# Constants of a multilevel attention made during the experts, and one far product for four heads

## The diff under test

A new class holds the attention's constant tiles. The zeroing is issued on GpSimd after the experts' probabilities are there, the small constants on VectorE at the beginning of the experts, and the counts on VectorE between the two halves of the experts' tokens. The attention's stage no longer makes or waits for them. In the mixes the four far products of a block become one with 128 output columns. `vx` holds four 128-column blocks per tile and half; each head's columns are non-zero only in the rows of its own pooled keys, as before.

```diff
+    def small(self, dve, g, s_own):
+        dve.wait_ge(g.early.sem["mla_first"], 48)
+        dve.wait_ge(g.early.sem["mla"], 9 * 16)
+        dve.tensor_scalar(self.bqs[:], g.early.tiles["mla_bqk"][:, 0:self.GROUPS], self.DH ** -0.5, None, ALU.mult)
+        dve.tensor_copy(self.mask16[:, 0], g.early.tiles["mla_maskadd"][:])
+        dve.tensor_copy(self.ident16[:], g.ident[:])
+        dve.tensor_reduce(self.own4[:], g.ident[:].rearrange("p (h d) -> p h d", h=self.HG), AX.X, ALU.add).then_inc(s_own, 1)
+
+    def zeros(self, pool, s_zero):
+        pool.memset(self.vx[:], 0.0).then_inc(s_zero, 1)
+        pool.memset(self.vw[:], 0.0).then_inc(s_zero, 1)
+        pool.memset(self.xsum[:], 0.0).then_inc(s_zero, 1)
...
+    def counts(self, dve, g, s_own, s_zero):
+        dve.wait_ge(s_own, 1)
+        dve.wait_ge(s_zero, 1)
...
+        for w in range(2):
+            for s in range(TB):
+                dve.tensor_scalar(self.vx[:, s, w, :, :, self.DH], own, count[:, w:w + 1], None, ALU.mult)
+                dve.tensor_scalar(self.vx[:, s, w, :, :, self.DH + 1], own, present[:, 2 * s + w:2 * s + w + 1], None, ALU.mult)
...
@@ route_and_experts
             def _(pool):
+                pool.wait_ge(s_prob, 1)
+                g.multi.zeros(pool, s_zero)
...
                 dve.memset(ones16[:], 1.0).then_inc(s_const, 1)
+                g.multi.small(dve, g, s_own)
                 dve.wait_ge(s_in, 48)
...
                 norm.offsets(dve, 0)
+                g.multi.counts(dve, g, s_own, s_zero)
@@ multilevel_attention
-                pool.memset(xsum[:], 0.0).then_inc(s_set, 1)
                 pool.memset(k[:, :, 0:NEAR], 0.0).then_inc(s_set, 1)
-                pool.memset(vx[:], 0.0).then_inc(s_set, 1)
-                pool.memset(vw[:], 0.0).then_inc(s_set, 1)
...
-                            for h in range(HG):
-                                pe.matmul(p_o[h * PAD:(h + 1) * PAD, cols], vx[:, j, w, group, h, :], pT[:, 4, cols], start=True, stop=False)
+                            pe.matmul(p_o[:, cols], vx[:, j, w, group].rearrange("p h e -> p (h e)"), pT[:, 4, cols], start=True, stop=False)
                             for h in range(HG):
                                 mm = pe.matmul(p_o[h * PAD:(h + 1) * PAD, cols], vw[:, slot(j), w, group * HG + h, :], pT[:, h, cols],
...
-                pe.wait_ge(s_set, 6)
-                pe.wait_ge(s_const, CONST)
+                pe.wait_ge(s_set, 1)
```

More of the change, by code:

```diff
@@ L1191, in _, with __init__, sb @@
                            .then_inc(s_res[s], 1)
+class Multi:
+    HEADS, DH, GROUPS, HG, PAD, EXTRA, NEAR, OPENS = 16, 8, 4, 4, 32, 40, 64, 2
+    def __init__(self, nc, ctx):
+        def sb(name, shape, dt=F32):
+            return ctx.enter_context(nc.sbuf_tensor(f"mla_{name}", shape, dt))
+        self.vx = sb("vx", [P, TB, 2, self.GROUPS, self.HG, self.PAD])
+        self.vw = sb("vw", [P, 3, 2, self.HEADS, self.PAD])
+        self.xsum = sb("xsum", [P, TB, self.EXTRA])
+        self.own4 = sb("own4", [P, self.HG])
+        self.mask16 = sb("mask16", [P, 1, 2 * self.NEAR], BF16)
+        self.ident16 = sb("ident16", [P, P], BF16)
+        self.bqs = sb("bqs", [P, self.GROUPS])
+    def small(self, dve, g, s_own):
[6 more added lines that the diff above has]
+    def zeros(self, pool, s_zero):
+        DH, NEAR = self.DH, self.NEAR
+        pool.memset(self.vx[:], 0.0).then_inc(s_zero, 1)
+        pool.memset(self.vw[:], 0.0).then_inc(s_zero, 1)
+        pool.memset(self.xsum[:], 0.0).then_inc(s_zero, 1)
+        pool.wait_ge(s_zero, 2)
+        pool.memset(self.vw[:, :, :, :, DH:DH + 2], 1.0).then_inc(s_zero, 1)
+        pool.wait_ge(s_zero, 4)
+        pool.memset(self.vw[0:NEAR, self.OPENS, 0, :, DH + 1:DH + 2], 0.0).then_inc(s_zero, 1)
+    def counts(self, dve, g, s_own, s_zero):
+        dve.wait_ge(s_own, 1)
+        dve.wait_ge(s_zero, 1)
+        count, present = g.early.tiles["mla_count"], g.early.tiles["mla_present"]
+        own = self.own4[:].unsqueeze(1).to_broadcast([P, self.GROUPS, self.HG])
+        for w in range(2):
+            for s in range(TB):
+                dve.tensor_scalar(self.vx[:, s, w, :, :, self.DH], own, count[:, w:w + 1], None, ALU.mult)
+                dve.tensor_scalar(self.vx[:, s, w, :, :, self.DH + 1], own, present[:, 2 * s + w:2 * s + w + 1], None, ALU.mult)
 EXPERTS, EXPERT_HID = 8, 512
@@ L1242, in route_and_experts @@
         s_out, s_first = ph.two("out"), ph.sem("first")
+        s_zero, s_own = ph.sem("zero"), ph.sem("own")
         with nc.Block() as block:
@@ L1468, in multilevel_attention @@
         bqk = g.early.tiles["mla_bqk"]
-        bqs = ph.sb("bqs", [P, GROUPS])
+        bqs = g.multi.bqs
         bv = g.early.tiles["mla_bv"]
@@ L1473, in multilevel_attention @@
         s_first, s_in = g.early.sem["mla_first"], g.early.sem["mla"]
-        present = g.early.tiles["mla_present"]
         mean_of = g.early.tiles["mla_mean_of"]
[L1476 to L1480, removed]
+        mask16, ident16, own4 = g.multi.mask16, g.multi.ident16, g.multi.own4
         by8 = ph.sb("by8", [P, 128])
@@ L1484, in multilevel_attention @@
         by64 = ph.sb("by64", [P, 16])
-        xsum = ph.sb("xsum", [P, TB, EXTRA])
+        xsum = g.multi.xsum
         xmean = ph.sb("xmean", [P, TB, EXTRA])
@@ L1492, in multilevel_attention @@
         kx = ph.sb("kx", [P, 2, GROUPS, HG, EXTRA])
-        vw = ph.sb("vw", [P, 3, 2, HEADS, PAD])
-        vx = ph.sb("vx", [P, TB, 2, GROUPS, HG, PAD])
+        vw, vx = g.multi.vw, g.multi.vx
         top = ph.sb("top", [P, GROUPS, HG, 5])
@@ L1509, in multilevel_attention @@
         p_o = ph.ps("o", [P, CH])
-        s_set, s_const, s_pool, s_xe, s_xr = (ph.sem(n) for n in ("set", "const", "pool", "xe", "xr"))
+        s_set, s_pool, s_xe, s_xr = (ph.sem(n) for n in ("set", "pool", "xe", "xr"))
         s_bias = ph.sem("bias")
@@ L1517, in multilevel_attention @@
         EARLY = GROUPS
-        CONST = 6
         CHUNK = 12 * EXTRA
         CHUNKS = [(group, lo, min(TB * EXTRA, lo + CHUNK)) for lo in range(0, TB * EXTRA, CHUNK) for group in range(GROUPS)]
-        OPENS = 2
+        OPENS = g.multi.OPENS
         ITEMS_OF = {0: (0, 1, 2), 1: (3, 4, 5), 2: (6, 7)}
@@ L1840, in _ @@
                 act.wait_ge(s_first, 48)
-                act.wait_ge(s_const, 1)
                 for item in range(ITEMS):
@@ L1845, in _ @@
                     keep_pooled_keys(None, "K", chunk)
-                act.wait_ge(s_set, 6)
                 keep_values(None, "V", 0, slot(0))
@@ L1955, in _ @@
                 dve.wait_ge(s_first, 48)
-                dve.tensor_scalar(bqs[:], bqk[:, 0:GROUPS], SCALE, None, ALU.mult).then_inc(s_const, 1)
                 dve.wait_ge(s_in, INS * 16)
-                dve.wait_ge(s_set, 1)
                 pooled()
[L1960 to L1970, removed]
                 for last in (EARLY - 2, EARLY - 1):
@@ L3195, in transformer @@
             layer_norm(nc, g)
+            multi = ExitStack()
+            g.multi = Multi(nc, multi)
             with (nc.sbuf_tensor("expert_w1", [P, EXPERTS, EXPERT_HID], F32) as g.expert_w1,
@@ L3201, in transformer @@
             multilevel_attention(nc, g)
+            multi.close()
             layer_norm(nc, g)
```

## What the kernel has to compute

```python
def _pool(x, s):                       # mean over s tokens
    return x.reshape(bh, n // s, s, d).mean(axis=2)
def _mla(q, k, v, m, p, L):            # m = 64, p = 8, L = 4
    ...
    Kls, Vls = [k], [v]
    for l in range(L):
        Kls.append(_pool(k, m * 2**l // p)); Vls.append(_pool(v, m * 2**l // p))
    # near: each query against 64 keys of its own and the previous block of 64
    # far: for each level, each query against the 8 pooled keys of the previous block of m * 2**(l-1)
    mn = maxes.min(axis=-1)            # the smallest of the levels' maxima
    exps = [jnp.exp(A - mn) for A in As]
    # weights: scales[l] * exps[l] / sum, near product plus one far product per level
    out = einsum(C0, Vwin) + sum(einsum(Cs[l], Vprev[l]))
return o @ W_proj + b_proj
```

## Where the time went without the edit

| | |
|---|---|
| time, median of 3 runs | 1409.05 us (1407.57 to 1413.51) |
| profiled execution | 1417.13 us, span 1415.3 us on its slowest core |
| spans of the 8 cores | 1389.8 to 1415.3 us |
| PE / DVE / ACT / POOL busy | 84% / 69% / 55% / 36% |
| end of the experts, 470 to 553.5 us: PE, DVE, ACT, POOL busy | 79.33, 26.39, 30.08, 2.58 us |
| start of the attention, 553.5 to 596 us: the same | 34.08, 29.35, 14.94, 16.40 us, granted clock 0.76 |
| its rounds and the start of the next stage, 596 to 713 us | 85.38, 69.31, 53.33, 10.05 us, granted clock 0.87 |

### Profiler output for the unedited kernel

How to read it: one execution, slowest core, us unless ns; L and a number is a source line. 1 busy time by engine, 2 the same in 40 slices (tenths; PEclk the granted TensorE clock), 3 DMA queues, 4 the chain that set the end, 5 groups by cost and what they waited for, 6 DMA issues and landing times. The chain is left out here.

```text
span 1415.3 us, 39130 instructions; the slowest of 8 cores (1389.8 to 1415.3 us)
## 1 busy us (share of the span) xinstructions
PE 1186.7 (84%) x15647; PEld 820.0 (58%) x15647; DVE 973.3 (69%) x2047; ACT 783.0 (55%) x1297; POOL 502.5 (36%) x420
## 2 busy tenths in 40 slices
PE   5999999994849998788575779989888899898984
PEld 3566666663526775566343456666666666566663
DVE  2788888884357425666344778888888778778862
ACT  2788888883313433355322456666756666566662
POOL 0000000002100003100104877777777767776740
PEclk7899999997768999799676899999999999999996
DMA  5400000001300000000200224333333333333220
GB/s 165 114 19 20 20 20 19 20 12 33 103 3 1 1 0 1 1 3 3 87 17 1 56 70 101 78 87 97 88 95 81 91 79 88 84 86 78 65 66 14
DMA packets 70805, 73.17 MB, mean 52 GB/s; under 512 B 25867, under 2 KB 44577, under 8 KB 70370
## 3 DMA queue, kind: packets, MB, share of 16 engines
q1 hardware_dynamic: 70626, 70.68, 19.4%
HBM read 34.39 MB, written 2.95 MB: 26 GB/s over the span
## 5 line engine op out<-in xcount | busy, mean ns | idle before, releaser
L3092 POOL TENSOR_TENSOR loc_rot<-loc_rot,loc_part 128x512 f32<-128x512 f32 x120 | 153.7, 1282 | 140.7 <-DVE loc_part L2805 140.7
L2623 PE MATMUL loc_p_w<-local_wqkv,loc_sT 128*128 128x512 f32 x360 | 195.6, 628 | 3.7 <-DVE loc_part L2805 2.2
L634 DVE CUSTOM_DVE_ANT_0 att_biased<-att_p_s,time_bias 128x1024 f32<-128x1024 f32 x128 | 156.3, 1222 | 43.5 <-ACT att_probs L684 28.3
L3100 POOL TENSOR_TENSOR loc_rnorm<-loc_floor,minus_half 128x16 f32<-128x16 f32 x60 | 173.6, 2906 | 0.2
L684 ACT ACTIVATE att_probs<-att_biased,att_least 128x1024 f32<-128x1024 f32 x128 | 147.5, 1152 | 46.6 <-DVE att_least L634 42.6
L575 PE MATMUL att_p_t<-ident,att_probs 128*128 128x128 f32 x1024 | 142.6, 277 | 6.8 <-DVE att_pT L642 5.4
L2803 DVE TENSOR_TENSOR loc_rot<-loc_p_w,local_table 128x512 f32<-128x512 f32 x120 | 82.6, 689 | 92.0 <-ACT loc_square L2964 78.4
L575 PEld LDWEIGHTS att_p_t<-ident,att_probs 128*128 128x128 f32 x1024 | 118.3, 142 | 43.2 <-issue 15.8
L2964 ACT ACTIVATE loc_square<-loc_p_w 128x512 f32<-128x512 f32 x120 | 69.3, 606 | 93.9 <-PE loc_p_w L2623 93.9
L721 POOL COPY att_v<-v_all 128x64 f32<-128x64 f32 x16 | 3.8, 238 | 272.0 <-PE att_p_o L587 272.0
L642 DVE COPY att_pT<-att_p_t 128x512 f32<-128x512 f32 x128 | 87.8, 686 | 3.0 <-PE att_p_t L575 3.0
(11 more groups left out here) (426 smaller groups left out, 2548.2 us busy)
## 6 DMA issues: line engine op xcount, KB each, us to landing
loc_vw<-loc_v SPq DMA_DIRECT2D x478, 64.0 KB, 2.0
local_wqkv<-in_L_ffn_Wqkv SPq DMA_DIRECT2D x36, 256.0 KB, 3.9
local_wo<-in_L_ffn_Wo SPq DMA_DIRECT2D x6, 512.0 KB, 4.2
q_pair<-q_terms SPq DMA_DIRECT2D x48, 48.0 KB
k_pair<-k_terms SPq DMA_DIRECT2D x48, 48.0 KB
local_w<-in_L_ffn_W1p SPq DMA_DIRECT2D x6, 384.0 KB, 3.3
prj_xT<-in_L_attn_xT SPq DMA_DIRECT2D x2, 1024.0 KB, 9.4
expert_w<-in_L_ffn_w SPq DMA_DIRECT2D x1, 2048.0 KB, 10.7
```

The lines of the kernel that those rows point to most:

```text
L634: dve.tensor_tensor_reduce(biased[:, t % 2, :], p_s[t % 2][:], g.time_bias[:, TB - 1 - t:TB - 1 - t + SEQ], 1.0, -NEG, ALU.add, ALU.min, l ...
L2623: pe.matmul(p_w[n % 2][:], sT[:, step % 2, 0:P], ly.wqkv[:, side(step), m * CH:(m + 1) * CH], start=True, stop=True)\
L3092: pool.tensor_tensor(rot[:, m], rot[:, m], part[:, m], ALU.add).then_inc(s_add, 1)
L3100: pool.tensor_tensor(rnorm[:, half], floor_[:, half], g.minus_half[:, 0:LOCAL_HEADS], ALU.pow).then_inc(s_pow, 1)
```

## Measured

The kernel now needs 1.6% more time.

The changed kernel took 1431.95 us in the median of 4 runs (1430.81 to 1435.24), the kernel before 1408.53 us (1407.57 to 1413.51). The ratio is 1.0158, 95% interval 1.0134 to 1.0182: slower by 23 us. Here and in the experiments, executions in which the cores of one die showed a lower granted clock and ran longer are left out.

What follows compares the result with a forecast made beforehand. It took the attention's start, where a product waits for the counts, and the mixes ScalarE waits for to set the time: 1409 - 7.5 + 13.5 = 1415 us, between 1403 and 1423.

Steps and rivals of the forecast that it cites:

- Moving the work into the experts costs nothing there: Experts: the small work moved there counts as nothing, since VectorE and GpSimd are mostly idle (26.4 and 2.6 of 83.5 us).
- The start gets 7 to 8 us shorter: Attention's start: no wait for the counts, minus 5.6 us, and fewer cold products, an estimated 2 us more.
- One product streams as much as four side by side, so it saves nothing: Mixes: one product for four heads streams the same 64 columns twice, so no streaming time is saved.
- Each change between whole and quarter arrays costs, 0.22 us for a pair, seven pairs more in a mix: Mixes: seven more changes each direction, 7 x 0.22 = 1.5 us a mix, perhaps 1.9 with unhidden weight loads.
- The price back to the whole array: Mixes, quarter to whole: next product starts 0.25 us after the block before, where 0.12 would do; 0.13 us lost.
- The price from whole to quarter arrays: Mixes: four 128-column products should take 0.45 us, the next starts after 0.54; 0.09 us lost.
- All of it is exposed: Mixes: ScalarE starts only when a mix ends and the exponentials follow in order, so the whole lengthening counts.
- the second term: Mixes: eight of them get longer through array changes and unhidden weight loads, plus 12 to 15 us in all.
- The rival: Mixes: weights load under quarter products, changes cost nothing, only the start's gain remains, 1401 us; faster by over 0.5% had 0.16.

## Review

### Why the prediction was right in direction and wrong in size

The main cause of the 23 us is that a wide product on the whole array stands between near products on quarter arrays in each of a mix's eight blocks: in most part TensorE's changes between the two, in a smaller part the wide product itself. With the product alone in the kernel it was 29.3 us slower (ratio 1.0207, 1.0182 to 1.0233), with the moved constants alone 8.3 us faster (0.9941, 0.9918 to 0.9963). ScalarE's wait for a mix grew from 2.15 to 5.12 us, and for the last one, which ran in part (before) or all (after) at half clock, from 3.05 to 8.15.

- *Moving the work into the experts costs nothing there.* Right as far as can be told: with the constants alone the time fell by about what the start gains, and the attention behind the experts started at 551.2 us in the mean of the cores, 550.3 before, in the changed kernel at 549.6.
- *The start gets 7 to 8 us shorter: 5.6 us of waiting and an estimated 2 us of cold clock.* Right: to the first mix 8.3 us in the mean of the cores (9.4 on the slowest), and 8.3 us in the time with the constants alone.
- *One product streams as much as four side by side, so it saves nothing.* Right, but it stopped there. It charged at most 0.4 us a mix for weight loads that 64 columns don't hide. Measured: with all wide products of a mix in a row, ahead of all near ones, the far part took 1.90 us and ScalarE waited 3.17 us instead of 2.15. The loads of the 16 wide instructions were 0.111 us apart, 0.22 us a product of two, where the eight narrow instructions that do the same on four quarter arrays took 0.11 us together. In the same trace, whole-array instructions with 128 streamed columns took 0.116 us each. Halving the columns gained nothing, which fits a limit at the load of 128 weight columns. The term was 1.02 us a mix and not up to 0.4, 8 us in all and not up to 3; about 0.9 of it is the product and 0.12 the one change that this order still has inside the mix. The trace shows the spacing; that the load sets it is argued. The Trainium skill, TensorE: Matmul & The Clock Gate, section LDWEIGHTS (loading the stationary operand), has the time of a weight load go with its columns P, P / 1.2 ns: for 128 columns an estimate of 107 ns. That agrees with the 111 ns between the 16 loads (1.86 us from the first to the end of the last, that one 0.19), which ran at a granted clock of 1.00. At a granted clock of 0.50 the measured time is another: four such loads, in the kernel with the wide products in pairs, took 0.93 us with a last one of 0.29 to 0.33, so they were 0.20 to 0.21 us apart (timeline of that kernel):

```profile
687.41 0.93 PEld L1723 LDWEIGHTS mla_p_o<-mla_pT,mla_vx 128*128 128x128 f32 x4 [0.17 <-issue]
```

- *Each change between whole and quarter arrays costs, 0.22 us for a pair, seven pairs more in a mix.* The mechanism is right and the price was low: with one, four and eight pairs of changes a mix was waited for 3.17, 4.00 and 5.12 us, 0.28 us a pair, 1.95 us a mix for seven pairs and not 1.5. The price back to the whole array was right: the next product starts 0.25 us after the near ones, 0.13 to 0.14 lost. The price from whole to quarter arrays was taken from a change to tiles of 32 rows in another stage, 0.09 us, and is about 0.15 here (0.37 us less the 0.22 of the wide product). The Trainium skill, TensorEngine Tiling (Array Packing), section Tiling Modes, Key Properties, says that a change of the tiling mode drains TensorE. The traces agree in that each change costs time; that it is a drain they don't show.
- *All of it is exposed.* Right. With the product in the changed kernel a round at full clock grew from 12.27 to 15.24 us, by the same 2.97 us as the mix.
- *Not in the sum: the clock in the rounds.* On the slowest core TensorE fell to half clock in two of the rounds and again ahead of the last mix, which ran at half clock throughout; that cost 4.6 us beyond the mixes, 5.7 in the mean of the cores. It comes with the alternating mixes: over the rounds of the slowest core the granted clock was 0.88 with the wide product alone, 0.98 with the constants alone and 1.00 with all wide products first. With the wide products in pairs the last mix ran at half clock on three of the eight cores and on all eight in the changed kernel. What in the mixes brings the clock down stays open.

So the step that failed is the second term, "eight mixes, plus 12 to 15 us": it was 23.8 us, and some 5 more by the clock. Two prices in it were too small, the wide product's (0.9 us a mix, not up to 0.4) and the changes' (2.1, not 1.5), and the clock was left out. The time of 1415 us and the upper end of 1423 were too low. The direction stood, as the mechanism of the larger term was right, but the prediction leaned on it weakly: it gave 0.40 to slower by over 0.5% and 0.44 to a change within 0.5%. The rival, that weight loads run under the quarter products and changes cost nothing, at 1401 us, was far off.

### What to carry to other kernels

Before narrow products side by side are made one wide one, price the weight load as well as the stream: the wide product with its 64 streamed columns took 0.22 us, the four narrow ones side by side 0.11, most likely because the load of 128 columns has too little to hide under. Don't alternate whole-array and quarter-array products in a fine pattern: a pair of changes cost 0.28 us here, more than the wide product itself; put all products of one shape first, or leave them narrow. And measure the parts of a change alone: here 8 us gained by one half were buried under 29 us lost by the other.

### What the runs showed of the hardware

**A copy of VectorE can be held by a memset of GpSimd.** In the kernel before, six copies of VectorE into `xsum` began at about 556 us and all ended at about 561.0, just when GpSimd's zeroing of `vx` ended at 560.94 (timeline of the kernel before):

```profile
554.02 6.92 POOL L1560 MEMSET mla_vx<- 128x8192 f32 x1
...
556.07 4.95 DVE L1867 COPY mla_xsum<-mla_by 128x64 f32<-128x64 f32 x1
```

The same copy took 0.18 us after the change, with GpSimd idle. The first reduction ahead of the copies took 1.22 us both times, in the kernel before while GpSimd was zeroing and in the changed kernel while it was idle but for the start: it was not held. The Trainium skill, SBUF — State Buffer, section Who interferes with whom, describes a port pair that VectorE and GpSimd share and that one of them holds for a whole instruction; the rows agree for copies.

**Half clock stretches the alternating mix less than twofold.** The last mix of the kernel after ran at a granted clock of 0.50, the lower level of 1.2 GHz. TensorE had waited 0.86, 0.45 and 0.34 us ahead of the three groups of products before it. Window and timeline of the kernel after:

```profile
693.03:701.08 8.05, 7.98 (x80) 5.61 (x80) 0.00 (x0) 0.00 (x0) 0.00 (x0) 0.50 0.01 2
```

```profile
693.03 0.66 PE L1722 MATMUL mla_p_o<-mla_pT,mla_vx 128*128 128x64 f32 x2 [0.73 <-issue]
693.62 0.44 PE L1724 MATMUL mla_p_o<-mla_pT,mla_vw 128*32 128x64 f32 x8
693.99 0.69 PE L1722 MATMUL mla_p_o<-mla_pT,mla_vx 128*128 128x64 f32 x2
```

A block takes 0.99 us here and 0.61 at full clock, 1.6 times as long, and ScalarE waited 8.15 us and not 5.12. In the kernel before, where the last mix began at a granted clock of 0.50, a group of eight narrow instructions took 0.21 us and not 0.112, 1.9 times as long (timeline of the kernel before):

```profile
681.73 0.47 PE L1686 MATMUL mla_p_o<-mla_pT,mla_vx 128*32 128x64 f32 x8
681.94 0.47 PE L1688 MATMUL mla_p_o<-mla_pT,mla_vw 128*32 128x64 f32 x8
682.15 0.47 PE L1686 MATMUL mla_p_o<-mla_pT,mla_vx 128*32 128x64 f32 x8
```
